# First tile of an embedding-interaction kernel: identity products before two transposes, eight gathers without waits, K's second load issued with the first

## The chip, the cores and the metric

One of the eight cores of one Trainium2 chip runs the kernel. The metric is device time in microseconds; three runs of the kernel before gave 458.48, 459.31 and 459.61 us, median 459.31.

## The reference, cut to what matters

1024 samples with 32 categorical fields each. Each field has its own table of 64-wide float32 rows; `ids` picks a row per sample and field. For every pair of fields i < j (496 pairs) a 64 x 64 matrix K of that pair joins the two rows to one number; the 496 numbers and 16 dense features go through a small network:

```
e = stack([tbl_f[ids[:, f]] for f in range(32)], axis=1)      # 1024 x 32 x 64
z = einsum('bne,hne,bnh->bn', e[:, ROW], K, e[:, COL])         # 496 pairs (ROW < COL)
h = concatenate([z, dense_ctx], axis=1)                        # 1024 x 512
h = maximum(h @ W_top1 + b_top1, 0)                            # 512 -> 512
h = maximum(h @ W_top2 + b_top2, 0)                            # 512 -> 256
y = h @ W_top3                                                 # 256 -> 1
```

Everything is float32.

## The kernel before, in words

The samples are cut into 8 tiles of 128 (`TILES`), and each tile into 32 blocks (`NB`), each of up to 16 pairs. A block is three steps. TensorE (PE) multiplies transposed embeddings with K into a slot `u_ps` of PSUM (`block_u`; there are three slots); VectorE (DVE) multiplies that with the other field's rows (`multiply`); and the products are summed over 64 numbers. There are two kinds of blocks, in an order written out by hand ("SSSTTSSS..."). In a straight block (S) the samples are on the partitions: PE line 577, DVE line 502, the sums by ScalarE (ACT, line 404) and DVE (line 511). In a turned block (T) K is the stationary operand and the samples are in the columns: PE line 570, DVE line 484, the sums by PE against a pattern `pick_sb` (line 591). Blocks 0, 1 and 2 are straight, 3 and 4 turned.

The rows of the tables are fetched by GpSimd (POOL), one indirect DMA per field and tile (line 363, "gather"), into `emb`. PE transposes them in parts (`turn_part`, line 555) into a PSUM slot, and DVE copies the result to `emb_t` (`copy_turned`, line 471). In the first tile there are seven parts (`FIRST_PARTS`): part 0 is fields 0 to 7, part 1 fields 8 to 11, part 2 fields 12 to 15, and so on by fours. `FIRST_TURN_AT` puts the transposes of part 1 in front of block 2 and those of part 2 in front of block 4. PE, DVE and ACT each work strictly in their written order; for example DVE's copy of part 2 stands behind its product of block 3.

POOL's gathers of the first tile write into fresh memory. `FIRST_GATHERS` nevertheless gives some of them a wait (line 353): gather 10 for DVE's copy of part 0, 12 for the product of block 0, 14 for that of block 1, 16 for the copy of part 1, 18 for the product of block 2, 20 for that of block 3.

K (8 MB) is read from memory once, in 16 loads of two blocks each, by SP (line 381). Each load has a semaphore, for which PE waits at the first tile's blocks (line 564). SP issues load 0 at once, then waits until part 0 is gathered (line 379) and issues loads 1, 2 and 3; loads 4 and 5 follow when part 1 is gathered, 6 and 7 when part 2 is, and so on. The dense features and the network's weights follow K in SP's queue.

The network of tile t runs on PE, ACT and DVE between the blocks of tile t + 1; `side_ps` is its PSUM bank, which nothing uses in the first 23 blocks of the first tile. Gathers of tile t + 1 run during tile t, each with a wait for a step of the tile before.

Of the kernel before, what the change touches and what calls it, by code (L numbers as in the profile page):

```python
# [14 lines left out]
P = 128  # L15
# [83 lines left out]
def parts_of(t):  # L99

    return (FIRST_PARTS, SECOND_PARTS)[t] if t < 2 else PARTS


def part_of(parts, n):
# [19 lines left out]
    ("u", 0), ("u", 1), ("u", 3), ("pick", 15), ("u", 4), ("u", 5), ("u", 6), ("u", 8), ("mlp", 0)]  # L124


FIRST_GATHERS = {10: ("turn", 0), 12: ("u", 0), 14: ("u", 1), 16: ("turn", 1), 18: ("u", 2), 20: ("u", 3),
                 21: ("turn", 2), 22: ("u", 4), 23: ("u", 5), 24: ("u", 6), 25: ("turn", 3), 26: ("u", 7),
                 27: ("u", 8), 28: ("u", 9), 29: ("turn", 4), 30: ("u", 10), 31: ("u", 11)}
SECOND_GATHERS = [  # L130
# [69 lines left out]
K_WITH_PART = [4, 6, 8, 10, 12, 14, 16]  # L200

FIRST_TURN_AT = {0: 0, 2: 1, 4: 2, 7: 3, 10: 4, 16: 5, 21: 6}
EARLY_TURN_AT = 27
FIRST_EARLY_TURN_AT = 28
# [14 lines left out]
def slot_uses():  # L221

    uses = []
    for t in range(TILES):
        for n in range(NB):
            if t == 0 and n in FIRST_TURN_AT:
                uses.append(("turn", 0, FIRST_TURN_AT[n]))
            uses.append(("u", t, n))
# [15 lines left out]
def turned(t, n):  # L244

    return SLOT_USE["turn", t, part_of(parts_of(t), n)] + 1
# [19 lines left out]
def build(nc, ids, tables, k_pairs, dense, w1, b1, w2, b2, w3, ident, pick, out):  # L266
    with ExitStack() as ctx:
        def sb(name, shape, dt=F32):
            return ctx.enter_context(nc.sbuf_tensor(name, shape, dt))
# [19 lines left out]
        id_sb = sb("id_sb", [P, P])  # L289
# [4 lines left out]
        side_ps = ctx.enter_context(nc.psum_tensor("side_ps", [P, 4, P], F32))  # L294
# [44 lines left out]
        def _(pool):  # L339
            pool.wait_ge(first_ids_loaded, 16)  # L340
            for t in range(TILES):
                if t == 1:
                    pool.wait_ge(ids_loaded, 16)
                for f in range(FIELDS):
                    part = next(p for p, (_, stop) in enumerate(parts_of(t)) if f < 2 * stop)
                    arrived = (first_gathered, second_gathered)[t][part] if t < 2 else gathered[t % EMBS][part]

                    if t == 0 and f in FIRST_GATHERS or t == 1 and f < len(SECOND_GATHERS):
                        kind, at = SECOND_GATHERS[f] if t else FIRST_GATHERS[f]
                        if kind == "pick":  # L350
# [17 lines left out]
        @block.sync  # L368
        def _(sp):
            by_tile = ids.rearrange("(t p) f -> p t f", p=P)  # L370
            sp.dma_start(ids_sb[:, 0], by_tile[:, 0]).then_inc(first_ids_loaded, 16)
            sp.dma_start(id_sb[:], ident).then_inc(id_loaded, 16)
            sp.dma_start(ids_sb[:, 1:], by_tile[:, 1:]).then_inc(ids_loaded, 16)
            c = 0
            for p, stop in enumerate(K_WITH_PART):
                while c < stop:
                    if c == 1 or (c > 1 and c == K_WITH_PART[p - 1]):
                        first, last = FIRST_PARTS[p]
                        sp.wait_ge(first_gathered[p], 16 * 2 * (last - first))
                    cols = slice(K_AT[c * K_PER_LOAD], K_AT[min((c + 1) * K_PER_LOAD, NB)])  # L380
                    sp.dma_start(k_sb[:, cols], k_pairs[:, cols]).then_inc(k_loaded[c], 16)
                    c += 1
            sp.dma_start(pick_sb[:], pick).then_inc(pick_loaded, 16)
            for t in range(TILES):
                sp.dma_start(h0[t][:, STRAIGHT:], dense[bass.ts(t, P), :]).then_inc(dense_loaded, 16)
            sp.dma_start(w1_sb[:], w1.rearrange("(c p) n -> p c n", p=P)).then_inc(weights_loaded, 16)
            sp.dma_start(w2_sb[:], w2.rearrange("(c p) n -> p c n", p=P)).then_inc(weights_loaded, 16)
            sp.dma_start(w3_sb[:], w3).then_inc(weights_loaded, 16)
            sp.dma_start(b1_sb[:], b1).then_inc(weights_loaded, 16)
            sp.dma_start(b2_sb[:], b2).then_inc(weights_loaded, 16)  # L390
            for t in range(TILES):
                sp.wait_ge(y_copied, t + 1)
                sp.dma_start(out[:, bass.ts(t, P)], y_row[:, bass.ts(t, P)]).then_inc(stored, 16)
            sp.wait_ge(stored, 16 * TILES)
# [69 lines left out]
        def _(dve):  # L464
            def copy_turned(t, part):
                at = SLOT_USE["turn", t, part]
                dve.wait_ge(slot_filled, at + 1)
                first, last = parts_of(t)[part]

                turned_half = u_ps[at % USLOTS][:].rearrange("p (h m b) -> p m h b", h=HALVES, b=P // 2)  # L470
                nc.vector.tensor_copy(emb_t[t % 2][:, first:last, :].rearrange("p m (h b) -> p m h b", h=HALVES),  # L471
                                      turned_half[:, :last - first]).then_inc(slot_emptied, 1)
# [42 lines left out]
            for t in range(TILES):  # L515
                for n in range(NB):
                    if t == 0 and n in FIRST_TURN_AT:
                        copy_turned(0, FIRST_TURN_AT[n])
                    multiply(t, n)
# [17 lines left out]
        def _(pe):  # L537
# [6 lines left out]
            def turn_part(t, part):  # L544
                first, stop = parts_of(t)[part]
                if t < 2:
                    pe.wait_ge((first_gathered, second_gathered)[t][part], 16 * 2 * (stop - first))
                else:
                    pe.wait_ge(gathered[t % EMBS][part], 16 * 2 * (stop - first) * (t // EMBS))
                u = slot_free(SLOT_USE["turn", t, part])  # L550
                for m in range(first, stop):
                    for half in range(HALVES):
                        rows = slice(half * P // 2, (half + 1) * P // 2)
                        at = half * BANK + (m - first) * P // 2
                        done = nc.tensor.transpose(u[:, at:at + P // 2],  # L555
                                                   emb[t % EMBS][rows, 2 * m * EMBED:(2 * m + 2) * EMBED],
                                                   id_sb[rows, rows])
                done.then_inc(slot_filled, 1)

            def block_u(t, n):  # L560
                pe.wait_ge(slot_emptied, turned(t, n))
                u = slot_free(SLOT_USE["u", t, n])
                if t == 0:
                    pe.wait_ge(k_loaded[n // K_PER_LOAD], 16)
                if TURNED[n]:
                    (m, _, _), = BLOCKS[n].lower
                    for d in range(LOW):
                        for half in range(HALVES):
                            rows = slice(half * EMBED, (half + 1) * EMBED)
                            done = nc.tensor.matmul(  # L570
                                u[:, half * BANK + d * P:half * BANK + (d + 1) * P],
                                k_sb[rows, K_AT[n] + d * P:K_AT[n] + (d + 1) * P],
                                emb_t[t % 2][rows, m], start=True, stop=True)
                else:
                    for half, m, s, w in BLOCKS[n].pieces():
                        rows = slice(half * EMBED, (half + 1) * EMBED)
                        done = nc.tensor.matmul(  # L577
                            u[:, half * BANK + s * EMBED:half * BANK + (s + w) * EMBED], emb_t[t % 2][rows, m],
                            k_sb[rows, K_AT[n] + s * EMBED:K_AT[n] + (s + w) * EMBED], start=True, stop=True)
                done.then_inc(slot_filled, 1)  # L580
# [96 lines left out]
            for t in range(TILES):  # L677
                if t == 1:
                    pe.wait_ge(weights_loaded, 80)
                    pe.wait_ge(dense_loaded, 16 * TILES)  # L680
                for n in range(NB):
                    if t == 0 and n in FIRST_TURN_AT:
                        turn_part(0, FIRST_TURN_AT[n])
                    block_u(t, n)
                    if t > 0:
                        if n == LATE_SPREAD_AT:
                            late_spread(t - 1)
                        if n == HIDDEN1_AT:
                            hidden1(t - 1, 0)
                        if n == LATE_HIDDEN1_AT:  # L690
                            hidden1(t - 1, 1)
                        if n == HIDDEN2_AT:
                            hidden2(t - 1)
                        if n in own_turns(t):
                            turn_part(t, own_turns(t)[n])
                    if n == SUMS_AT:
                        if t == 0:
                            pe.wait_ge(pick_loaded, 16)
                        sums(t)
                    if n == LATE_SUMS_AT:  # L700
                        late_sums(t)
                    if early_turn(t, n):
                        turn_part(t + 1, 0)
                    if n == (SPREAD_AT if t + 1 < TILES else LAST_SPREAD_AT):
                        pick_sums(t, 2 * PORTION, 3 * PORTION)
# [59 lines left out]
```

## Time and profile before

| | |
|---|---|
| three runs, median | 459.31 us |
| profiled execution | 460.42 us, of it span 458.6 us |
| PE busy | 397.9 us, 87% of the span |
| DVE busy | 358.7 us, 78% |
| ACT busy | 319.5 us, 70% |
| POOL busy | 241.7 us, 53% |

A busy share is the time in which an engine worked on at least one instruction, divided by the span. A record is one instruction as the profiler saw it; a float32 matmul leaves two of them on PE and two weight loads on PEld. In the timelines neighbouring instructions of one kind are merged: a row gives their start, the time from the first start to the last end, their line and their count, and in brackets the idle time ahead and what ended it.

### The profile page before, as it was taken

Reading aid. Unit: us, or ns where it says so; the run is one execution under the profiler, and the core shown is the slowest. Engines: PE = TensorE matmul, PEld = TensorE weight load, DVE = VectorE, ACT = ScalarE, POOL = GpSimd, SP = SyncE. Lnnn points to the kernel's source line nnn. Section 1 sums busy time; section 2 is a strip of 40 time slices with the busy share of each in tenths; the row PEclk is TensorE's granted clock in tenths of the full one; section 3 lists DMA queues with packets and bytes.
Section 4 is the critical chain, followed back from the end, with each engine's and each line's share of the span. In section 5 each row is a group of like instructions: output and inputs, shape, how many; then the busy total and the mean of one; then the engine's idle time right before and its main releaser. Section 6 shows DMA issues by size and latency. Waiting matters only on the chain.

```text
span 458.6 us, 13206 instructions
## 1 busy us (share of the span) xinstructions
PE 397.9 (87%) x4464; PEld 290.8 (63%) x4464; DVE 358.7 (78%) x512; ACT 319.5 (70%) x2887; POOL 241.7 (53%) x260
## 2 busy tenths in 40 slices
PE   0537868699998999999989999999999999999996
PEld 0324635567766676667756686668676786668775
DVE  0327765579988989888888889888888989899981
ACT  1236645379684987688776897588796878589863
POOL 6655553546655655556555556555655656551000
PEclk9978888799999999999999999999999999999999
DMA  3565570101111111111111111111111111110000
GB/s 74 164 226 159 159 212 16 19 17 25 22 22 22 25 22 22 23 21 25 24 22 22 20 25 24 23 21 26 21 24 22 25 21 23 22 24 9 2 2 1
DMA packets 14563, 19.25 MB, mean 42 GB/s; under 512 B 7192, under 2 KB 7840, under 8 KB 14496
## 3 DMA queue, kind: packets, MB, share of 16 engines
q0 software_dynamic: 8192, 8.40, 9.9%
q1 hardware_dynamic: 6304, 10.00, 6.9%
q8 instruction: 36, 0.59, 0.5%
q14 instruction: 31, 0.25, 0.2%
HBM read 18.39 MB, written 0.00 MB: 40 GB/s over the span
## 4 chain that ended last, share of the span: by engine, by line
PE 81%; DVE 7%; issue 6%; another core or an unknown queue 2%; POOL 2%; DMA 2%; ACT 1%; DVEq 0%
PE u_ps L570 29%; PE u_ps L577 23%; PE side_ps L591 14%; PE side_ps L625 6%; DVE prod_t L484 3%; PE side_ps L636 3%; PE u_ps L555 3%; DVE prod_s L502 2%; POOL emb L363 2%; DMA emb<-tbl,ids_sb 1%; PE u_ps L657 1%; PE side_ps L649 1%; DVE emb_t L471 1%; PE side_ps L617 1%
## 5 line engine op out<-in xcount | busy, mean ns | idle before, releaser
L404 ACT ACTIVATE prod_s<-prod_s 128x64 f32<-128x64 f32 x1408 | 294.8, 342 | 123.6 <-DVE prod_s L502 65.9
L363 POOL DMA_INDIRECT emb<-tbl,ids_sb x256 | 241.5, 943 | 173.4 <-PE u_ps L570 51.2
L404 ACT ACTIVATION_READ_ACCUMULATOR prod_s<-prod_s 128x1 f32 x1408 | 273.9, 256 | 6.9 <-issue 6.7
L484 DVE TENSOR_TENSOR prod_t<-u_ps,emb_t 128x1024 f32<-128x1024 f32 x128 | 156.0, 1219 | 47.9 <-remote 19.5
L570 PEld LDWEIGHTS u_ps<-emb_t,k_sb 64*128 64x128 f32 x2048 | 134.7, 193 | 60.4 <-issue 27.1
L502 DVE TENSOR_TENSOR prod_s<-u_ps,emb 128x512 f32<-128x512 f32 (+4 forms) x224 | 151.7, 721 | 21.9 <-PE u_ps L577 18.0
L570 PE MATMUL u_ps<-emb_t,k_sb 64*128 64x128 f32 x2048 | 148.6, 285 | 19.2 <-issue 7.4
L577 PE MATMUL u_ps<-k_sb,emb_t 64*128 64x512 f32 (+5 forms) x704 | 134.8, 498 | 12.8 <-DVE prod_t L484 6.7
L577 PEld LDWEIGHTS u_ps<-k_sb,emb_t 64*128 64x128 f32 x704 | 64.4, 195 | 39.3 <-issue 19.1
L591 PE MATMUL side_ps<-prod_t,pick_sb 128*32 128x256 f32 x1024 | 69.2, 389 | 2.1 <-issue 2.0
L511 DVE TENSOR_REDUCE h<-prod_s 128x4 f32<-128x256 f32 x128 | 52.3, 409 | 0.0
L591 PEld LDWEIGHTS side_ps<-prod_t,pick_sb 128*32 128x32 f32 x1024 | 35.9, 111 | 24.2 <-issue 8.3
L471 DVE COPY emb_t<-u_ps 128x512 f32<-128x512 f32 (+2 forms) x29 | 21.5, 740 | 20.4 <-PE u_ps L555 19.2
L555 PE MATMUL u_ps<-id_sb,emb 64*128 64x64 f32 x256 | 16.2, 240 | 20.6 <-DMA emb<-tbl,ids_sb 17.0
L625 PE MATMUL side_ps<-h_t,w_sb 128*128 128x128 f32 x224 | 29.5, 282 | 2.2 <-issue 2.2
L555 PEld LDWEIGHTS u_ps<-id_sb,emb 64*128 64x128 f32 x256 | 12.5, 146 | 29.5 <-issue 23.9
L625 PEld LDWEIGHTS side_ps<-h_t,w_sb 128*128 128x128 f32 x224 | 26.6, 191 | 4.2 <-issue 2.2
L636 PE MATMUL side_ps<-h_t,w_sb 128*128 128x128 f32 x112 | 14.4, 281 | 0.0
L636 PEld LDWEIGHTS side_ps<-h_t,w_sb 128*128 128x128 f32 x112 | 13.0, 191 | 0.8
L418 ACT ACTIVATE h_t<-side_ps,b_sb 128x128 f32<-128x128 f32 x28 | 9.8, 642 | 0.0
L413 ACT ACTIVATE h_t<-side_ps 128x512 f32<-128x512 f32 x7 | 6.1, 876 | 0.0
L649 PE MATMUL side_ps<-h_t,w_sb 128*1 128x128 f32 x32 | 4.8, 271 | 0.5 <-DVE h_t L534 0.5
(23 smaller groups left out, 34.1 us busy)
## 6 DMA issues: line engine op xcount, KB each, us to landing
k_sb<-k_pairs SPq DMA_DIRECT2D x9, 512.0 KB, 4.2
emb<-tbl,ids_sb POOLq DMA_INDIRECT x256
k_sb<-k_pairs SPq DMA_DIRECT2D x6, 480.0 KB
w_sb<-w SPq DMA_DIRECT2D x1, 1024.0 KB
w_sb<-w SPq DMA_DIRECT2D x1, 512.0 KB
k_sb<-k_pairs SPq DMA_DIRECT2D x1, 448.0 KB, 4.3
h<-dense SPq DMA_DIRECT2D x8, 8.0 KB
out<-y_row SPq DMA_DIRECT2D x8, 0.5 KB
```

Of the source, the lines that this page charges most:

```text
L363: nc.gpsimd.indirect_dma_start(emb[t % EMBS][:, f * EMBED:(f + 1) * EMBED], None, tables[f], bass.IndirectOffsetOnAxis(ap=ids_sb[:, t, f:f ...
L404: done = nc.scalar.activation(slot, slot, ACT.Copy, accum_out=acc_ps[:, t % 2, column:column + 1])
L471: nc.vector.tensor_copy(emb_t[t % 2][:, first:last, :].rearrange("p m (h b) -> p m h b", h=HALVES), turned_half[:, :last - first]).then_in ...
L484: done = nc.vector.tensor_tensor(prod_t[at % TRING][:].rearrange("p (h x) -> p h x", h=HALVES), u, low.unsqueeze(1).to_broadcast([P, HALVE ...
L502: done = nc.vector.tensor_tensor(product[:, :, cols], u[:, :, cols], low, ALU.mult)
L511: nc.vector.tensor_reduce(h0[t][:, column:column + ON_DVE], product[:, cols].rearrange("p (n e) -> p n e", e=EMBED), AX_X, ALU.add,).then_ ...
L555: done = nc.tensor.transpose(u[:, at:at + P // 2], emb[t % EMBS][rows, 2 * m * EMBED:(2 * m + 2) * EMBED], id_sb[rows, rows])
L570: done = nc.tensor.matmul(u[:, half * BANK + d * P:half * BANK + (d + 1) * P], k_sb[rows, K_AT[n] + d * P:K_AT[n] + (d + 1) * P], emb_t[t ...
L577: done = nc.tensor.matmul(u[:, half * BANK + s * EMBED:half * BANK + (s + w) * EMBED], emb_t[t % 2][rows, m], k_sb[rows, K_AT[n] + s * EMB ...
L591: done = nc.tensor.matmul(side_ps[quad:quad + QUAD, :T_CHUNKS].rearrange("p c b -> p (c b)"), pick_sb[:, 30 - 2 * place:62 - 2 * place], p ...
L625: done = nc.tensor.matmul(side_ps[:, m], w1_sb[:, c, m * P:(m + 1) * P], h0_t[:, c], start=(c == 0), stop=(c == 3))
L636: done = nc.tensor.matmul(side_ps[:, m], w2_sb[:, c, m * P:(m + 1) * P], h1_t[:, c], start=(c == 0), stop=(c == 3))
```

## The change

Three edits, all in the first tile.

- In front of the transposes of part 1 and of part 2, ahead of the wait for their gathers, PE runs eight products of half of the identity matrix (64 rows) with itself into `side_ps`; nobody reads the result.
- Gathers 10 to 17 have no wait. Gather 18 waits for the copy of part 1, gather 19 for the product of block 2; gather 20 and those behind it wait as before.
- K's load 1 is issued directly behind load 0; SP's wait for part 0's gathers now stands before load 2.

```diff
-FIRST_GATHERS = {10: ("turn", 0), 12: ("u", 0), 14: ("u", 1), 16: ("turn", 1), 18: ("u", 2), 20: ("u", 3),
+FIRST_GATHERS = {18: ("turn", 1), 19: ("u", 2), 20: ("u", 3),
                  21: ("turn", 2), 22: ("u", 4), 23: ("u", 5), 24: ("u", 6), 25: ("turn", 3), 26: ("u", 7),
...
+WARM_BEFORE = {1: 8, 2: 8}
...
-                    if c == 1 or (c > 1 and c == K_WITH_PART[p - 1]):
+                    if c == 2 or (c > 2 and c == K_WITH_PART[p - 1]):
                         first, last = FIRST_PARTS[p]
                         sp.wait_ge(first_gathered[p], 16 * 2 * (last - first))
...
+            def stay_warm(count):
+
+                half = slice(0, P // 2)
+                for _ in range(count):
+                    nc.tensor.matmul(side_ps[:, 0], id_sb[half], id_sb[half], start=True, stop=True)
...
                     if t == 0 and n in FIRST_TURN_AT:
+                        stay_warm(WARM_BEFORE.get(FIRST_TURN_AT[n], 0))
                         turn_part(0, FIRST_TURN_AT[n])
```

## Rows read from the trace of the kernel before

**Rows 1.** The page, part 4: the chain that ended last, by engine.
```profile
PE 81%; DVE 7%; issue 6%; another core or an unknown queue 2%; POOL 2%; DMA 2%; ACT 1%; DVEq 0%
```

**Rows 2.** Windows: stretch, length, busy us (instructions) by engine, PEclk, DMA share, GB/s.
```profile
0.00:14.20 14.20, 0.00 (x0) 0.00 (x0) 0.00 (x0) 1.28 (x1) 8.83 (x13) 1.00 0.29 65
14.20:25.60 11.40, 8.12 (x46) 5.33 (x46) 5.37 (x10) 4.71 (x43) 7.46 (x8) 1.00 0.75 247
25.60:31.20 5.60, 0.34 (x4) 0.20 (x4) 0.00 (x0) 1.86 (x14) 2.91 (x4) 0.73 0.66 207
...
98.00:149.00 51.00, 48.60 (x566) 35.93 (x564) 44.34 (x64) 38.69 (x357) 29.44 (x33) 1.00 0.12 22
```

**Rows 3.** Timeline of POOL: start, us, line, operation, idle before and its releaser.
```profile
2.83 1.08 POOL L363 DMA_INDIRECT emb<-tbl,ids_sb  x1 [2.39 <-DMA ids_sb<-ids]
...
14.20 0.94 POOL L363 DMA_INDIRECT emb<-tbl,ids_sb  x1 [0.30 <-issue]
...
19.75 0.94 POOL L363 DMA_INDIRECT emb<-tbl,ids_sb  x1 [1.59 <-issue]
...
28.48 0.94 POOL L363 DMA_INDIRECT emb<-tbl,ids_sb  x1 [0.30 <-issue]
```

**Rows 4.** Timeline of PE, first tile.
```profile
14.28 0.69 PE L555 MATMUL u_ps<-id_sb,emb 64*128 64x64 f32 x8 [14.28 <-DMA emb<-tbl,ids_sb]
15.75 3.56 PE L577 MATMUL u_ps<-k_sb,emb_t 64*128 64x192 f32 x14 [0.78 <-DVE emb_t L471]
20.93 0.47 PE L555 MATMUL u_ps<-id_sb,emb 64*128 64x64 f32 x4 [1.61 <-DMA emb<-tbl,ids_sb]
21.93 2.08 PE L577 MATMUL u_ps<-k_sb,emb_t 64*128 64x512 f32 x4 [0.52 <-DVE emb_t L471]
23.79 1.53 PE L570 MATMUL u_ps<-emb_t,k_sb 64*128 64x128 f32 x16
...
33.21 2.08 PE L570 MATMUL u_ps<-emb_t,k_sb 64*128 64x128 f32 x16 [6.48 <-DVE emb_t L471]
...
40.47 1.16 PE L570 MATMUL u_ps<-emb_t,k_sb 64*128 64x128 f32 x16 [0.92 <-DVE emb_t L471]
41.47 1.03 PE L577 MATMUL u_ps<-k_sb,emb_t 64*128 64x512 f32 x4
```

**Rows 5.** The chain of waits in order of time: start, us, what.
```profile
11.70 2.38 DMA emb<-tbl,ids_sb
17.21 3.23 DMA emb<-tbl,ids_sb
25.60 5.66 another core or an unknown queue
107.53 1.98 PE side_ps L625 x16
```

**Rows 6.** DVE: one row of its waits (us in total, times, longest), then its timeline.
```profile
DVE prod_t L484 <- remote: 19.5, 5, 5.7
31.28 1.22 DVE L484 TENSOR_TENSOR prod_t<-u_ps,emb_t 128x1024 f32<-128x1024 f32 x1 [5.68 <-remote]
35.34 1.23 DVE L484 TENSOR_TENSOR prod_t<-u_ps,emb_t 128x1024 f32<-128x1024 f32 x1 [2.18 <-issue]
72.39 1.23 DVE L484 TENSOR_TENSOR prod_t<-u_ps,emb_t 128x1024 f32<-128x1024 f32 x1 [3.12 <-remote]
```

**Rows 7.** Timeline of POOL around 62 to 70 us.
```profile
62.37 0.94 POOL L363 DMA_INDIRECT emb<-tbl,ids_sb  x1 [2.75 <-DVE prod_t L484]
...
69.91 0.94 POOL L363 DMA_INDIRECT emb<-tbl,ids_sb  x1 [0.30 <-issue]
```

**Rows 8.** Timelines of ACT and PE around 71 us.
```profile
70.79 0.16 ACT L404 ACTIVATION_READ_ACCUMULATOR prod_s<-prod_s 128x1 f32 x1 [0.45 <-issue]
...
71.52 0.26 ACT L404 ACTIVATE prod_s<-prod_s 128x64 f32<-128x64 f32 x1 [0.35 <-issue]
...
71.53 0.38 PE L591 MATMUL side_ps<-prod_t,pick_sb 128*32 128x256 f32 x1 [0.32 <-issue]
```

## The prediction

> **What bounds the kernel now.** I read the chain of waits first. PE carries 81% of it [rows 1], so from the second tile on the kernel is a PE program; the change touches only the first tile, so what counts there is where PE stands still. The windows say where: from 14.20 to 25.60 PE is busy 8.12 of 11.40 us, and from 25.60 to 31.20 0.34 of 5.60 us, with DVE at nothing at all [rows 2]. The chain puts a 5.66 us wait without a known releaser there [rows 5]: DVE's first product of a turned block (I call it T0) starts at 31.28, although its PE block began at 23.79 and took 1.53 us [rows 4, 6].
>
> What stands beside that wait is POOL. Its gathers need 1.247 us each when nothing holds them (19.75 to 28.48 are eight in a row, seven intervals) [rows 3]. DVE has five such waits, 19.5 us together, all on line 484, the longest 5.7 us [rows 6]. At the two that I show, POOL has a row of gathers without a pause behind it, and DVE goes on 1.9 us (28.48 + 0.94 to 31.28) and 1.5 us (69.91 + 0.94 to 72.39) after the last one ends [rows 3, 6, 7]. In the second no K load is in flight, and ScalarE, which needs nobody there, starts something only after 0.7 us (70.79, 71.52), and PE starts its next record together with it, at 71.53 [rows 8]. So I read it as a hold-up: some 6 us of unbroken gathering beside working engines (19.75 to 25.60; 62.37 to about 69) slow PE, DVE and ScalarE to a crawl until POOL pauses [rows 3, 5, 7, 8].
>
> The clock matters too. The column shows 1.00 before 25 us, but four records of 512 columns took 2.08 us at 21.93 and 1.03 us at 41.47 [rows 4]: PE starts at the 1.2 GHz level. It rose within the block at 23.79, after PE had worked since 20.93 with one short gap, and the window of the stall averages 0.73 [rows 2, 4]; the block at 33.21 again took 2.08 us against 1.16 at 40.47.
>
> **Gathers 10 to 17.** Four waits go (gathers 10, 12, 14, 16); 18 now waits for part 1's copy instead of block 2's product, 19 for block 2's product, 20 for T0 as before. Gather 17 starts at 14.20 + 8 x 1.247 = 24.18 and ends at 25.12, against 26.92 before (28.48 + 0.94 is the end of 19; two less) [rows 3]. Part 1's last gather (11) starts at 16.69 instead of 17.21. It landed 3.23 us after its start with three K loads beside it, and the last of part 0 2.38 us after its start without any [rows 5]: it now lands between 19.1 and 19.9, against 20.44. The K loads of parts 1 and 2 are issued behind these landings and move with them. What is late next is not data but the engines: POOL now has no pause from 2.83 to 25.12, where it had pauses, the longest 1.59 us before 19.75 [rows 3].
>
> **K's second load.** It leaves SP about 0.5 us behind the first and lands before part 0's gathers, which end at 14.08 (11.70 + 2.38) [rows 5]; the DMA engines are 0.29 busy up to 14.20 [rows 2]. Block 2's PE work waited for part 1 and its copy, not for this load, so I take 0; it leaves two loads instead of three behind part 0, which is inside the bounds of part 1 above. Cover lost, it would cost part of one gather's landing, under 1 us.
>
> **Identity products.** Eight fp32 products of 128 columns are 16 records. None is in the trace; the nearest row is 16 records of 128 columns in 1.98 us at 107.53 [rows 5], in a stretch with a granted clock of 1.00, 2.4 GHz [rows 2]; so 3.96 at 1.2 GHz. Below these ends lies only the block form that runs both halves of the rows side by side (1.16 us) [rows 4], which this can't: all eight use one half. They stand ahead of the wait for the gathers. The first eight start when block 1 ends, 15.75 + 3.56 = 19.31 [rows 4]; alone they would end at 21.3 to 23.3, where part 1's transposes began at 20.93. The second eight follow block 3.
>
> **Sum (main case: the hold-up comes earlier).** The engines work from 14.28 beside gathers without a pause; about 6 us later, at 20, the crawl sets in. PE has done 3 of the 16 records. POOL can't go past gather 17, since part 1 isn't turned, so it pauses at 25.12 and the engines go on 1.7 us later (mean of 1.9 and 1.5), at 26.8. At one record per 0.71 us PE did 9 more meanwhile; 4 are left, at 0.25 us, 1.0. Before, from part 1's transposes (20.93) to the point where DVE was ready for T0 (25.60) were 4.67 us [rows 4, 5]. T0 then starts at 26.8 + 1.0 + 4.67 = 32.5, 1.2 later than 31.28, with no second hold-up, as gathers 18, 19 and 20 each wait for something.
>
> Second eight: before, block 4 started 1.93 us after T0 (33.21 less 31.28). Now PE ends block 3 0.3 before T0 (25.32 against 25.60), and block 4 needs 1.98 more, transposes (0.47 at 1.2 GHz, half of it at 2.4) and the copy with its way there and back (20.93 + 0.47 to 21.93: 0.53) [rows 4]: 2.45 after T0, so 0.5 later; at 1.2 GHz the 1.98 and the transposes double, 4.7, 2.7 later. I take 0.5: PE has then worked from 26.8 on, longer than it had before its rise at 24. Against that, block 4 takes 1.16 instead of 2.08 us [rows 4], and the blocks behind it shorten as well; but what DVE has to gain there is its idle time, 2.18 us before 35.34 [rows 6], and I take 1.2 of it, block 4's 0.92 and a third more (ends 0 and 1.6). Sum: 1.2 + 0.5 - 1.2 = 0.5 us later. The profiled execution took 460.42 us (span 458.6), the median of the three runs is 459.31, 1.1 less; so 460.9 for the profiled one and **459.8 us** as the median. Its own range: if the crawl begins only once part 1 is turned (23 to 24), POOL goes on to gather 18 and pauses at 26.4, the engines resume at 28.1 with block 2, and T0 starts near 30.5 to 31.8, which with the other two terms gives -1.5; its upper end is +2.2, with the gain at the end left out. That is 457.8 to 461.5.
>
> **Rivals.**
> - *No hold-up while the gathers run ahead (faster).* For it: PE's eight transposes at 14.28 and block 0 behind them ran undisturbed although POOL had then issued ten gathers without a pause. Against it: they overlapped with only 0.86 us of that row. PE ends the first eight at about 22.3 with a rise on the way, blocks 2 and 3 take 1.03 and 1.16 behind a copy, and T0 starts at 25.5, 5.8 earlier. If the run to gather 19 (ends 27.6) still holds DVE up, it starts at 29.3, 2.0 earlier. With the 0.5 of the second eight: 1.5 to 5.3 us gained, middle 3.4, **455.9 us**. It decides from T0 before 29.5. The Trainium skill, page "SBUF — State Buffer", section "Who interferes with whom", speaks for this: by it PE and ACT never wait for another engine's access, and a vector instruction with at most one SBUF operand doesn't contend with GpSimd; POOL's gathers then couldn't be the cause, and the time would be this rival's. ScalarE's starts every 0.7 us [rows 8] are what makes me doubt that here.
> - *The identity products themselves (slower).* One mechanism: both sets run at 1.2 GHz or at the crawl's pace, in PE's order ahead of work that could go. If the crawl begins at 19.3, six records are left at 26.8 (1.5), T0 starts at 33.0, 1.7 later; the second set at 1.2 GHz adds 2.7, and nothing comes back: +4.4, **463.7 us**. It decides from block 4 starting later than 37. For it: the clock needed PE's work from 15.75 to about 24 to rise. Against it: PE's gaps are filled now.
> - *The stall is not POOL's (no change).* If the wait at 25.60 has another cause and ends where it did, everything ahead of it hides: T0 at 30.5 to 31.3, 0 to 0.8 gained, **458.9 us**. For it: the profile names no releaser. Against it: the distance to POOL's last gather.
>
> **How the numbers follow.** Main case 0.36, no hold-up 0.34, identity products 0.18, stall of another cause 0.12. A measurement of this kernel can tell about 0.3%, 1.4 us, from no change. The main case is mostly inside that (0.25 of its 0.36, 0.08 slower, 0.03 faster), the fourth nearly so (0.09, 0.03 faster), the second nearly all faster (0.32), the third all slower: faster 0.38, same 0.36, slower 0.26. The range takes in the main case whole and cuts the last tenth off either side: 455.0 to 463.0.
>
> **What would show it.** Right: POOL's gathers without a pause up to 25.1 and a pause there; ScalarE at 0.7 us per start between 20 and 27; T0 at 32.5; block 4 at 1.16 us. Wrong: T0 before 29.5, or ScalarE undisturbed up to 25 us; then POOL's row of gathers doesn't hold up engines in the way I read it. A first tile that is shorter by more than 6 us, or a changed second tile, would overthrow the whole reading.

## The result: 0.7% slower

The changed kernel takes 462.1 us (median of 10 runs), the kernel before, run beside it, 459.01 (median of 10): ratio 1.0067, 95% interval 1.0047 to 1.0086. That is 3.1 us slower, where the forecast was no change (0.5 us slower); 462.1 lies inside the range of 455.0 to 463.0.

Windows of the kernel before, cut where PE begins the second layer of the first network (PE line 636 before, 643 after; the network of tile 0, which runs between the blocks of tile 1). Columns as in [rows 2].

```profile
0.00:122.01 122.01, 81.92 (x773) 58.57 (x773) 69.49 (x105) 63.07 (x555) 67.25 (x75) 0.89 0.36 102
122.01:458.60 336.59, 315.98 (x3694) 232.26 (x3692) 289.20 (x408) 256.48 (x2332) 174.45 (x185) 1.00 0.11 20
```

The same cut in the changed kernel, after the two stretches of the first tile that [rows 2] shows.

```profile
14.20:25.60 11.40, 7.88 (x42) 6.83 (x42) 1.91 (x4) 1.19 (x12) 8.49 (x9) 1.00 0.64 204
25.60:31.20 5.60, 1.22 (x4) 0.71 (x6) 1.81 (x4) 2.87 (x29) 0.94 (x1) 1.00 0.58 187
...
0.00:125.18 125.18, 86.30 (x805) 64.91 (x805) 69.42 (x105) 62.13 (x555) 67.24 (x75) 0.95 0.35 100
125.18:462.20 337.02, 315.99 (x3694) 232.28 (x3692) 289.11 (x408) 256.83 (x2332) 174.47 (x185) 1.00 0.11 20
```

Of the 3.60 us by which the spans differ (462.20 against 458.60), 3.17 lie ahead of the cut and 0.43 behind it, with the same instruction counts behind it. So what the change costs, it costs in this first quarter. In its first tile DVE and ScalarE are what changed: from 14.20 to 25.60 they worked 1.91 and 1.19 us, where [rows 2] has 5.37 and 4.71 (the third and fourth pair). PE kept its 8 us, of which some 3.2 are now identity products.

DVE in the changed kernel (start, us, line, operation, idle time ahead and what ended it):

```profile
15.01 0.69 DVE L472 COPY emb_t<-u_ps 128x512 f32<-128x512 f32 x1 [15.01 <-PE u_ps L556]
23.16 1.22 DVE L503 TENSOR_TENSOR prod_s<-u_ps,emb 128x256 f32<-128x256 f32 x3 [7.46 <-issue]
28.11 1.16 DVE L503 TENSOR_TENSOR prod_s<-u_ps,emb 128x128 f32<-128x128 f32 x2 [3.74 <-remote]
...
33.81 1.22 DVE L485 TENSOR_TENSOR prod_t<-u_ps,emb_t 128x1024 f32<-128x1024 f32 x1 [0.16 <-PE u_ps L577]
...
40.04 1.22 DVE L485 TENSOR_TENSOR prod_t<-u_ps,emb_t 128x1024 f32<-128x1024 f32 x1 [2.18 <-PE u_ps L577]
...
90.75 1.22 DVE L485 TENSOR_TENSOR prod_t<-u_ps,emb_t 128x1024 f32<-128x1024 f32 x1 [5.37 <-remote]
```

The profile writes "remote" or "issue" where it names no releaser: at "remote" something that it does not see ended the wait, at "issue" it sees nothing that the engine waited for. The long wait of [rows 5] and [rows 6] is no longer in front of T0 (33.81, only 0.16 us of waiting). It has moved ahead, onto DVE's very first products: 7.46 us before block 0's and 3.74 before block 1's. T0 itself is 2.53 us later than the 31.28 of [rows 6], the next turned product 4.70 later than its 35.34.

POOL beside it, first and last of the unbroken gathers and the next:

```profile
14.20 0.94 POOL L364 DMA_INDIRECT emb<-tbl,ids_sb  x1 [0.30 <-issue]
...
24.19 0.94 POOL L364 DMA_INDIRECT emb<-tbl,ids_sb  x1 [0.30 <-issue]
30.20 0.94 POOL L364 DMA_INDIRECT emb<-tbl,ids_sb  x1 [5.07 <-DVE emb_t L472]
```

PE, to be read beside [rows 4]:

```profile
19.11 3.19 PE L565 MATMUL side_ps<-id_sb 64*128 64x128 f32 x14
...
29.98 2.08 PE L584 MATMUL u_ps<-k_sb,emb_t 64*128 64x512 f32 x4 [7.04 <-DVE emb_t L472]
...
33.56 3.19 PE L565 MATMUL side_ps<-id_sb 64*128 64x128 f32 x14
...
37.91 2.08 PE L577 MATMUL u_ps<-emb_t,k_sb 64*128 64x128 f32 x16 [0.53 <-DVE emb_t L472]
```

Two things are to be seen. The first identity set ran from 19.11 at an even 0.21 us per record beside POOL's gathers; PE was not slowed, it then stood 7.04 us for DVE's copy of part 1. And both sets and block 4 took the durations of the 1.2 GHz level: from T0 to block 4 it is now 4.10 us (33.81 to 37.91), 1.93 before.

### The profile page after: what moved, and what is told of

It reads as the page before. It is cut to its first block, busy times and chain, and to the rows that moved or that the text cites. A ratio compares the mean times of both kernels' runs of the same rounds, so it can differ in the third digit from the quotient of the medians.

```text
span 462.2 us, 13270 instructions
## 1 busy us (share of the span) xinstructions
PE 402.3 (87%) x4496; PEld 297.2 (64%) x4496; DVE 358.5 (78%) x512; ACT 319.0 (69%) x2887; POOL 241.7 (52%) x260
## 4 chain that ended last, share of the span: by engine, by line
PE 80%; issue 7%; DVE 6%; DMA 3%; POOL 2%; another core or an unknown queue 2%; ACT 1%
PE u_ps L577 28%; PE u_ps L584 24%; PE side_ps L598 13%; PE side_ps L632 6%; PE side_ps L643 3%; PE u_ps L556 3%; DVE prod_t L485 2%; DVE prod_s L503 2%; DMA emb<-tbl,ids_sb 2%; POOL emb L364 2%; DVE emb_t L472 1%; PE u_ps L664 1%; PE side_ps L656 1%; PE side_ps L565 1%
## 5 line engine op out<-in xcount | busy, mean ns | idle before, releaser
L584 PE MATMUL u_ps<-k_sb,emb_t 64*128 64x512 f32 (+6 forms) x704 | 135.9, 501 | 19.6 <-DVE emb_t L472 8.6
L598 PE MATMUL side_ps<-prod_t,pick_sb 128*32 128x256 f32 x1024 | 66.6, 382 | 1.6 <-issue 1.6
L598 PEld LDWEIGHTS side_ps<-prod_t,pick_sb 128*32 128x32 f32 x1024 | 34.9, 109 | 22.4 <-issue 5.7
L565 PEld LDWEIGHTS side_ps<-id_sb 64*128 64x128 f32 x32 | 7.2, 330 | 0.6 <-issue 0.6
L565 PE MATMUL side_ps<-id_sb 64*128 64x128 f32 x32 | 7.2, 416 | 0.0
```

The source lines that it names most:

```text
L584: done = nc.tensor.matmul(u[:, half * BANK + s * EMBED:half * BANK + (s + w) * EMBED], emb_t[t % 2][rows, m], k_sb[rows, K_AT[n] + s * EMB ...
L598: done = nc.tensor.matmul(side_ps[quad:quad + QUAD, :T_CHUNKS].rearrange("p c b -> p (c b)"), pick_sb[:, 30 - 2 * place:62 - 2 * place], p ...
```

## The experiments

They ran in three groups, each on another chip, with the kernel before at 466.74, 467.33 and 460.17 us beside them; so ratios are compared, not times. The spans show where these chips differ: behind the cut used above the kernels of the first two groups take 341.9 to 342.6 us, those of the third 336.5 to 337.4.

My theory (H): gathers 1.25 us apart without a pause hold DVE up until POOL pauses, and the change let POOL run on earlier and longer. Rivals: the identity products in PE's order are what cost (I); the stall has nothing to do with POOL (N). A side question (R): whether products over half of the 128 rows bring the clock up at all.

### The three parts of the change alone

`e1_gathers_only`: the new table of waits, nothing else.

```diff
-FIRST_GATHERS = {10: ("turn", 0), 12: ("u", 0), 14: ("u", 1), 16: ("turn", 1), 18: ("u", 2), 20: ("u", 3),
+FIRST_GATHERS = {18: ("turn", 1), 19: ("u", 2), 20: ("u", 3),
```

> Only the edit of the gathers: 10 to 17 without waits, 18 and 19 with new ones; no identity products, K as before. Theory H (a row of gathers without a pause holds DVE up): POOL issues from 2.8 to 25.1 us without a pause, DVE's first products start at 23 us or later instead of 18.3, as in the changed kernel; the first turned product starts at 33 to 34 us (31.3 before, 33.8 changed), block 4 follows 2 us after it, at 35 to 36 (33.2 before, 37.9 changed): 2 us longer than before. Theory I (the identity products alone cost the 3 us): first products at 18.3, no change of the time or a gain up to 2 us.

Measured: ratio 1.0046 (1.0029 to 1.0063). DVE in its trace, then PE:

```profile
24.69 1.22 DVE L502 TENSOR_TENSOR prod_s<-u_ps,emb 128x256 f32<-128x256 f32 x3 [8.99 <-remote]
28.26 1.16 DVE L502 TENSOR_TENSOR prod_s<-u_ps,emb 128x128 f32<-128x128 f32 x2 [2.35 <-remote]
...
33.96 1.23 DVE L484 TENSOR_TENSOR prod_t<-u_ps,emb_t 128x1024 f32<-128x1024 f32 x1 [0.16 <-PE u_ps L570]
```

```profile
35.90 1.16 PE L570 MATMUL u_ps<-emb_t,k_sb 64*128 64x128 f32 x16 [1.77 <-DVE emb_t L471]
```

Without a single identity product DVE's first products wait 8.99 and 2.35 us, and T0 comes at 33.96, as in the whole change. From T0 to block 4 it is 1.94 us, as before. So the moved hold-up is the gathers' doing, and the 2.2 us between T0 and block 4 are the second identity set's. They do not last: without any identity product this kernel reaches the cut at 125.70, the whole change at 125.18, and the other three edits by themselves, on this chip, at 123.86, 122.24 and 122.22.

`e2_identity_only`: the two sets as in the change (64 rows), with the old waits and K as before.

```diff
+                        stay_warm(WARM_BEFORE.get(FIRST_TURN_AT[n], 0))
                         turn_part(0, FIRST_TURN_AT[n])
```

> Only the two sets of eight identity products, over 64 rows as in the change. Theory H: PE ends the first set at about 22.6 us (1.2 GHz), 1.7 us later than the transposes of part 1 began; POOL's gathers 16 to 19 move back by about that, and so do the end of the hold-up and the first turned product (32 to 33 us). The second set lies in the hold-up, where PE has nothing to do, and costs nothing: 1 to 1.5 us longer than before. Theory I: all of the change's 3 us. A third reading, that the clock rises early because PE is kept busy: blocks 2 and 3 at 2.4 GHz and no loss.

Measured: ratio 1.0017 (1.0005 to 1.0030). The clock had risen by about 19.2 here, and both sets ran at 2.4 GHz, blocks 2 and 3 behind the first set as well (1.13 and 1.06 us):

```profile
18.94 1.87 PE L565 MATMUL side_ps<-id_sb 64*128 64x128 f32 x14
...
23.80 1.95 PE L565 MATMUL side_ps<-id_sb 64*128 64x128 f32 x16
...
33.91 2.08 PE L577 MATMUL u_ps<-emb_t,k_sb 64*128 64x128 f32 x16 [6.68 <-DVE emb_t L472]
```

The second set ended at 25.75, inside the stall, and cost nothing there; block 4, behind 6.68 us of standing, was back at 2.08. The expectation's third reading, an earlier clock and no loss, got its clock, but a small loss was left.

`e3_identity_full`: the same with all 128 rows.

```diff
-                half = slice(0, P // 2)
...
-                    nc.tensor.matmul(side_ps[:, 0], id_sb[half], id_sb[half], start=True, stop=True)
+                    nc.tensor.matmul(side_ps[:, 0], id_sb[:], id_sb[:], start=True, stop=True)
```

> Only the identity products, but over all 128 rows; the same number, the same columns, the same places. In the changed kernel PE worked without a gap from 15.8 to 23 us and still took 2.08 us for the four records of block 2 at 30 us, so its clock had not risen. Theory R (products over half the rows don't make the clock rise): here the clock is up by 24 us at the latest, and the records of block 2 and 3 show it (1.0 us and 1.2 us), the first set ends up to 1 us earlier than in the run over 64 rows. Theory S (the rows are nothing to it): all durations as in the run over 64 rows. For the time both give within 1 us of that run.

Measured: 1.0014 (0.9998 to 1.0030), no different from `e2_identity_only`, though block 4 ran at 2.4 GHz. DVE, then PE:

```profile
25.83 0.42 DVE L472 COPY emb_t<-u_ps 128x256 f32<-128x256 f32 x1 [3.82 <-remote]
...
33.79 0.42 DVE L472 COPY emb_t<-u_ps 128x256 f32<-128x256 f32 x1 [2.77 <-remote]
```

```profile
34.27 1.16 PE L576 MATMUL u_ps<-emb_t,k_sb 64*128 64x128 f32 x16 [2.09 <-DVE emb_t L472]
```

DVE's hold-up stands in yet another place, in front of the copies of parts 1 and 2 (3.82 and 2.77 us), and block 4 at 1.16 us starts later than the 33.21 of [rows 4]. So a small shift of the work puts the hold-up on another instruction.

`e4_k_only`: K's second load with the first.

```diff
-                    if c == 1 or (c > 1 and c == K_WITH_PART[p - 1]):
+                    if c == 2 or (c > 2 and c == K_WITH_PART[p - 1]):
```

> Only K's second load moved forward. All theories: the time of before, within 0.5 us; part 1's gathers land 0.3 to 1 us earlier (20.4 before), the wait of 5.7 us at 25.6 us stays.

Measured: 1.0011 (0.9998 to 1.0025). With one K load fewer behind part 0, part 1's transposes start at 19.53 (20.93 in [rows 4]); the 1.4 us are lost at once, since DVE's copy waits behind its first products, which were held 3.54 us.

The three add up to 0.74% (0.46, 0.17, 0.11), against 0.67% for the whole: of 459 us, 2.1, 0.8 and 0.5, the last inside its error. By these figures (I) explains about a quarter and (H) the larger part; the intervals of `e1_gathers_only` and of the whole change overlap, so a cost of the identity products on top of the gathers is not told from nothing.

### The clock

`e5_early_half` and `e6_early_full`: the kernel before with 20 identity products ahead of part 0, where PE has nothing to do; over 64 rows in the one, over all 128 in the other.

```diff
+WARM_BEFORE = {0: 20}
```

> The kernel before with twenty identity products over 64 rows (40 records) in front of part 0's transposes, where PE otherwise waits until 14.2 us, and none elsewhere. Theory R (products over half the rows don't make the clock rise): the records keep a distance of 0.21 us from the first to the last, and block 0 runs as before, 3.56 us with block 1. Theory S (rows don't matter): the distance halves on the way, block 0 and 1 take 1.9 to 2.3 us. The time: within 1 us of before by both, since the gathers set the pace there.

> The same over all 128 rows. Both theories: the distance of the records halves before the last one, and blocks 0 and 1 take 1.9 to 2.3 us together if the clock stays up over the wait for part 0. Only by theory R does this differ from the run over 64 rows. The time: within 1 us of before.

Measured: 1.0021 (1.0005 to 1.0038) and 1.0011 (0.9990 to 1.0031). PE of the half:

```profile
3.60 8.90 PE L565 MATMUL side_ps<-id_sb 64*128 64x128 f32 x40 [3.60 <-DMA id_sb<-ident]
```

PE of the full kernel:

```profile
3.52 7.12 PE L564 MATMUL side_ps<-id_sb 128*128 128x128 f32 x40 [3.52 <-DMA id_sb<-ident]
13.96 0.46 PE L556 MATMUL u_ps<-id_sb,emb 64*128 64x64 f32 x8 [3.33 <-DMA emb<-tbl,ids_sb]
17.62 3.57 PE L583 MATMUL u_ps<-k_sb,emb_t 64*128 64x192 f32 x14 [3.19 <-DVE emb_t L472]
```

Two windows of it (columns as in [rows 2]):

```profile
8.60:12.50 3.90, 2.04 (x18) 1.84 (x17) 0.00 (x0) 0.00 (x0) 2.94 (x4) 1.00 0.12 25
...
17.60:21.30 3.70, 3.57 (x14) 2.33 (x14) 1.29 (x4) 0.51 (x5) 2.17 (x3) 0.50 0.56 212
```

Forty records of half the rows took 8.90 us, 0.22 each on the mean, and the transposes behind them 0.69 as in [rows 4]: the 1.2 GHz level throughout. Forty of all rows took 7.12, the last 18 of them 2.04 us, 0.11 each, and the transposes 0.46: the 2.4 GHz level from about 8.6 on. By block 0 it was gone again (granted clock 0.50, 3.57 us), and the time is no better. As a rule (R) doesn't hold: in `e9_after_paced` below the clock rose in the course of a set of half rows (2.34 us, where the changed kernel took 3.19). Both kernels lost time in a place that I had not thought of: block 0 came some 2 us later (17.6 against the 15.75 of [rows 4]), behind a DVE copy that was held without a releaser.

### The pause

`e7_pause`: the kernel before, in which POOL fills 128 x 384 numbers of scratch (0.43 us) and waits for that ahead of gathers 8 to 31 of tile 0 and the first 23 of tile 1. Nothing else changes.

```diff
+                    if t == 0 and f >= 8 or t == 1 and f < len(SECOND_GATHERS):
+                        nc.gpsimd.memset(rest_sb[:], 0.0).then_inc(rested, 1)
+                        rests += 1
+                        pool.wait_ge(rested, rests)
```

> The kernel before, and POOL clears a scratch tile of 384 columns ahead of each gather from the ninth of the first tile to the 23rd of the second, and waits for that: a gather then takes some 1.6 to 2 us instead of 1.25, as in the later tiles on average. Theory H (a row of gathers without a pause holds up the other engines): DVE's waits without a releaser (19.5 us before, five) shrink below 8 us, the first turned product starts at 26 to 28 us instead of 31.3, and the kernel is 5 to 15 us shorter. Rival K (K's loads or something else at the start holds DVE up): the waits stay, and the later gathers make it 0 to 5 us longer.

Measured: ratio 0.9835 (0.9815 to 0.9855), 1.65% faster than the kernel before. POOL's gathers stand 1.65 us apart while the pauses last. DVE:

```profile
17.50 1.22 DVE L509 TENSOR_TENSOR prod_s<-u_ps,emb 128x256 f32<-128x256 f32 x3 [1.96 <-issue]
19.16 1.16 DVE L509 TENSOR_TENSOR prod_s<-u_ps,emb 128x128 f32<-128x128 f32 x2 [0.44 <-PE u_ps L584]
...
24.56 1.23 DVE L491 TENSOR_TENSOR prod_t<-u_ps,emb_t 128x1024 f32<-128x1024 f32 x1 [0.22 <-PE u_ps L577]
...
100.02 1.15 DVE L509 TENSOR_TENSOR prod_s<-u_ps,emb 128x128 f32<-128x128 f32 x2 [3.46 <-remote]
```

POOL, from its last pause on:

```profile
88.60 0.43 POOL L367 MEMSET rest_sb<- 128x384 f32 x1
...
98.05 0.94 POOL L370 DMA_INDIRECT emb<-tbl,ids_sb  x1 [0.30 <-issue]
101.17 0.94 POOL L370 DMA_INDIRECT emb<-tbl,ids_sb  x1 [2.18 <-remote]
```

T0 comes at 24.56, 6.7 us ahead of [rows 6], with 0.22 us of waiting and a releaser that the profile names. Up to the last pause at 88.60 DVE has no "remote" wait at all, and its longest with "issue" is the 1.96 us in front of block 0; then eight gathers follow each other without a pause (89.30 to 98.05), and the next product is held for 3.46 us and goes on at 100.02, 1.0 us after the last of them ends. The same trace so shows both sides. Making POOL do more, and its gathers later, makes the kernel faster: (N) is out. The waits that are left without a releaser sum to 9.5 us of "remote", more than the 8 that I had expected, all behind the last pause; T0 came earlier than the 26 to 28 of the expectation. K's loads, the rival named there, are not needed for a hold-up either: in the kernel before DVE waits 5.36 us up to 87.20, when the DMA engines are 0.13 busy.

`e8_landing`: instead of the fill, POOL waits ahead of every third gather until the one before has landed.

```diff
+                    if (t == 0 and f >= 8 or t == 1 and f < len(SECOND_GATHERS)) and f > 0 and f % 3 == 2:
...
+                        pool.wait_ge(landed, 16 * (f - 2 * parts_of(t)[q][0]))
```

> The kernel before, and POOL waits ahead of every third gather of the same stretch until the gather before it has landed: never more than three without a pause, each pause 1.5 to 3 us. Theory H: the same as the run with the scratch tile, a little less, as a landing behind a K load takes over 3 us: DVE's waits without a releaser below 8 us, 3 to 12 us shorter. Rival K: no gain, 0 to 6 us longer.

Measured: ratio 1.0321 (1.0300 to 1.0343), slower. The hold-up is gone from the first products here too (17.40 and 19.09, as in `e7_pause`), but the rows now come late:

```profile
23.07 0.48 PE L559 MATMUL u_ps<-id_sb,emb 64*128 64x64 f32 x4 [4.01 <-DMA emb<-tbl,ids_sb]
```

So a second kind of spacing, without any fill, frees DVE's first products as well. It doesn't free DVE everywhere: a "remote" wait of 3.21 us comes at 84.46, beside three gathers in a row (79.95 to 83.39), so the row need not be long. And it brings the rows late: PE waits 50.1 us for them in all, 17.0 before, which costs more than the hold-up; (H) had led me to expect 3 to 12 us less, and the kernel is 15 us longer.

### The change with pauses

`e9_after_paced`: the whole change and the pauses of `e7_pause`. `e10_gathers_paced`: the new table of waits and the pauses.

> The changed kernel with a pause of POOL (a fill of 128 x 384 numbers of scratch, 0.43 us, and the wait for it) ahead of gathers 8 to 31 of tile 0 and the first 23 of tile 1, so that gathers stand 1.65 us apart and not 1.25. If gathers without a pause hold DVE up: the hold-up goes, DVE's first products start near 17.6 and 19.2, T0 between 26 and 28 (24.56 in the paced kernel before, and the first identity set pushes part 1 by about 2 us), block 4 pays for the second set at 1.2 GHz, about 2 us; ratio to the kernel before 0.987 to 0.994, that is 2 to 4 us slower than the kernel before with the same pauses (0.9835). If the change was slow because of the identity products and K's second load alone: no better than unpaced, 1.005 to 1.009.

> The gathers' part of the change alone (10 to 17 without waits) with the same pauses. If the missing pause and not the missing waits is what cost: same as the kernel before with pauses, 0.982 to 0.986, T0 near 24.6. If running ahead itself costs (rows that land beside K's loads): 0.988 or more, T0 later than 26.

Measured: 0.9856 (0.9817 to 0.9894) and 0.9861 (0.9822 to 0.9900). For the first I had expected 0.987 to 0.994; it is better than that, and neither differs from `e7_pause`. DVE of the first, then PE:

```profile
17.66 1.22 DVE L510 TENSOR_TENSOR prod_s<-u_ps,emb 128x256 f32<-128x256 f32 x3 [1.96 <-PE u_ps L591]
...
24.96 1.22 DVE L492 TENSOR_TENSOR prod_t<-u_ps,emb_t 128x1024 f32<-128x1024 f32 x1
```

```profile
19.10 2.34 PE L572 MATMUL side_ps<-id_sb 64*128 64x128 f32 x14
...
24.17 1.95 PE L572 MATMUL side_ps<-id_sb 64*128 64x128 f32 x16
27.39 0.47 PE L563 MATMUL u_ps<-id_sb,emb 64*128 64x64 f32 x4 [1.27 <-DMA emb<-tbl,ids_sb]
28.39 2.08 PE L584 MATMUL u_ps<-emb_t,k_sb 64*128 64x128 f32 x16 [0.53 <-DVE emb_t L479]
```

With the pauses the change costs nothing that can be measured. The eight gathers without waits are no trouble in themselves, the missing pauses are. And the identity sets are covered: the first puts T0 0.4 us later (24.96 against 24.56), the second ends at 26.12, before part 2's rows let the transposes start at 27.39. My 2 us for each set were a misreading: in the unpaced change the second set cost 2.2 because the rows of part 2 were already there when it ran.

### How long a pause, and where

`e11_pause_short`: as `e7_pause`, with a fill of 128 x 128 numbers (0.23 us; gathers 1.45 us apart). `e12_pause_tile0`: the long pause in tile 0 alone.

```diff
-        rest_sb = sb("rest_sb", [P, 384])
+        rest_sb = sb("rest_sb", [P, 128])
```

```diff
-                    if t == 0 and f >= 8 or t == 1 and f < len(SECOND_GATHERS):
+                    if t == 0 and f >= 8:
```

> The kernel before with a third of the pause: a fill of 128 x 128 numbers, estimated at 0.15 to 0.2 us, gathers about 1.35 to 1.5 us apart. If the hold-up eases with the length of the pause: about half of the gain, ratio 0.988 to 0.994, T0 between 26 and 29. If any break in the row is enough: as with the long pause, 0.982 to 0.986, T0 near 24.6. If a break this short does nothing: 0.998 to 1.003, T0 near 31.

> The kernel before with the long pause in tile 0 alone. If each hold-up costs in its own place: the first tile gains as with all pauses (T0 near 24.6), the wait of 3.1 us at 72 us in the second tile comes back, ratio 0.986 to 0.992. If the first tile's gain is the whole: 0.983 to 0.985.

Measured: 0.9949 (0.9928 to 0.9971) and 0.9940 (0.9915 to 0.9966). DVE of the short pause, then of the long pause in tile 0:

```profile
25.86 1.23 DVE L491 TENSOR_TENSOR prod_t<-u_ps,emb_t 128x1024 f32<-128x1024 f32 x1 [0.27 <-PE u_ps L577]
...
41.29 1.22 DVE L491 TENSOR_TENSOR prod_t<-u_ps,emb_t 128x1024 f32<-128x1024 f32 x1 [3.63 <-remote]
...
83.79 1.23 DVE L491 TENSOR_TENSOR prod_t<-u_ps,emb_t 128x1024 f32<-128x1024 f32 x1 [5.60 <-remote]
```

```profile
25.23 1.23 DVE L491 TENSOR_TENSOR prod_t<-u_ps,emb_t 128x1024 f32<-128x1024 f32 x1 [0.16 <-PE u_ps L577]
...
64.16 1.23 DVE L509 TENSOR_TENSOR prod_s<-u_ps,emb 128x1024 f32<-128x1024 f32 x1 [4.47 <-remote]
...
82.98 1.23 DVE L491 TENSOR_TENSOR prod_t<-u_ps,emb_t 128x1024 f32<-128x1024 f32 x1 [5.37 <-remote]
```

The short pause eases the hold-up but does not end it: T0 is nearly as early as with the long one, and waits of 3.63 and 5.60 us come up further on; about a third of the gain is left, where I had expected a half (0.988 to 0.994). For the pause in tile 0 alone I had expected 0.986 to 0.992: the first tile does gain its 6 us at T0, but the gathers of tile 1, unpaced, which POOL runs beside the later blocks of tile 0, hold DVE for 4.47 and 5.37 us. (My expectation placed that stretch in the second tile; only its gathers belong there.) The cut (the second layer of the first network) shows the order: 117.44 with the pause in tile 0 alone, 118.55 with the short one, 115.26, 115.11 and 114.98 in `e7_pause`, `e9_after_paced` and `e10_gathers_paced`, 122.01 before.

## Why the prediction missed

The measured 462.1 us lie inside the stated range by the range's width: they are above the 457.8 to 461.5 of the main case itself, and "slower" had the smallest of the three chances, 0.26. By its own steps:

- **POOL's row: right.** Gathers without a pause up to 25.12 were predicted; the last ends at 25.13 (24.19 + 0.94), with 5.07 us of pause behind it.
- **The onset of the hold-up: wrong.** "About 6 us later, at 20, the crawl sets in", for PE, DVE and ScalarE together. Nothing crawled in that stretch. DVE was held from its first product on: it was free at 15.70, and in the paced kernels that product starts at 17.5 to 17.7, so some 5.5 of the 7.46 us are hold-up. PE ran its first identity set untouched. ScalarE had nothing to do until DVE's product at 23.16 was done, and then started a pair of instructions every 0.2 us (24.41 to 26.34), not one every 0.7. Nor does DVE go on only when POOL pauses: the product at 23.16 came through while POOL's gathers went on to 25.13. Ahead of the prediction I had a rule that spoke against the crawl: the Trainium skill, page "SBUF — State Buffer", section "Who interferes with whom", by which PE and ACT never wait for another engine's access. On PE this stretch agrees (0.21 us per record from 19.11 on); another, shown below, has PE standing beside gathers. By the same section a vector instruction with at most one SBUF input does not contend with GpSimd outside the two-port modes, which tensor_tensor does not have. These products, one input in PSUM and one in SBUF, waited 7.46 and 3.74 us beside the gathers, and 1.96 and 0.44 with pauses between them. Whether it is their access that waits is not shown, but the conclusion that I had drawn, that gathers then could not be the cause, is overturned by the measurement, and the rival that went with it (455.9 us) fell.
- **The resumption: mis-sized.** Predicted 26.8, 1.7 us after POOL's last gather; DVE's second product started at 28.11, 3.0 us after it. The 5.67 us from there to T0 came out as 5.70 by luck, as they hold other work than I had counted: no identity record was left over, while block 2 ran at 1.2 GHz behind a product and a copy that I had as done. T0 was 2.53 us late instead of 1.2.
- **The second identity set: mis-sized.** I took 0.5 of the ends 0.5 and 2.7, because PE would have been at work since 26.8 and at 2.4 GHz. It had stood until 29.98, and the set ran at 1.2 GHz: 2.17 (4.10 less 1.93) at block 4, which by the cut are no longer to be seen (`e1_gathers_only`).
- **The clock's gain of 1.2: did not come.** Block 4 took 2.08 us, not 1.16. What came back, came later, beside the gathers of tile 1: from the turned product at 72.39 [rows 6] to the one at 87.20 it was 14.81 us before, from 77.53 to 90.75 it is 13.22 after, with hold-ups of 5.36 and 5.37 us in both. That is one wait for PE, in front of the third turned product of the stretch: 1.82 us before, 0.23 after. The 4.70 us of the turned product behind T0 were 5.14 at 77.53, 3.55 at 90.75 and 3.17 at the cut.
- **K's second load: right at no gain**, 0.11% and not told from nothing.

The sum, term by term: predicted 1.2 + 0.5 - 1.2 = 0.5; measured 2.53 + 2.17 - 1.53 = 3.17, and 0.43 behind the cut. The 1.53 is what remains, not block 4's gain; that it lies near 1.2 is luck. Of the rivals, "no hold-up" and "not POOL's" have fallen to `e1_gathers_only` and `e7_pause`. "The identity products" passed its mark (block 4 at 37.91, later than 37) by its second half alone; run by itself that edit cost 0.17%.

What stays open: how POOL's gathers hold DVE. The profile puts the waits down to "remote" or "issue", and the runs show that pauses between the gathers end or shrink them, not whether a signal to DVE, its instruction or its operands are what is late. It is not DVE alone that is late. PE in the kernel before, beside the six gathers from 78.39 to 85.56:

```profile
83.29 0.27 PE L570 MATMUL u_ps<-emb_t,k_sb 64*128 64x128 f32 x1 [0.32 <-issue]
84.03 0.28 PE L555 MATMUL u_ps<-id_sb,emb 64*128 64x64 f32 x2 [0.47 <-issue]
85.43 0.28 PE L555 MATMUL u_ps<-id_sb,emb 64*128 64x64 f32 x2 [1.13 <-issue]
86.85 0.49 PE L555 MATMUL u_ps<-id_sb,emb 64*128 64x64 f32 x4 [1.14 <-issue]
```

One or two records start per 0.7 or 1.4 us there, and ScalarE starts at 83.98, 84.70 and 85.41 in the same steps, until DVE's product comes at 87.20. So the crawl of all three engines that the prediction read from [rows 8] is seen again, and a cause that concerned DVE alone would not explain it; why PE was spared at 19.11 in the changed kernel is not known. Nor is the spacing the only condition: in `e5_early_half` and `e6_early_full` the first ten gathers ran as before, but DVE's first copy started at 16.93 and 16.88, against 15.01 before. Open too is why the clock rose at 19.2 in `e2_identity_only` and not in the changed kernel, with the same work on PE up to there.

## What to carry to other kernels

A wait without a releaser on one engine, beside another that works without a pause, is worth one experiment that makes the second engine slower: here 0.43 us of pause in front of each of 47 gathers gave 1.65%, where no reordering without pauses gained anything, and it turned the whole change from 0.67% slower into part of a kernel 1.4% faster than before. Waits that look needless may be the pauses that something else lives on. And work added "in a gap" costs by what its end delays in that run, a stall here, late rows there: cost it at both clock levels, and behind the stall as well as inside it.

## What was not expected of the hardware

- Beside a row of indirect gathers 1.25 us apart DVE's first product waited 8.99 us (`e1_gathers_only`), with pauses 1.96; at 1.45 us apart "remote" waits of up to 5.60 were left, at 1.65 us none (`e7_pause`, up to the end of its pauses).
- PE and ScalarE can be late beside the gathers too: one or two records of PE per 0.7 or 1.4 us from 83.29 to 86.85 in the kernel before.
- Forty records of TensorE over 64 rows stayed at the durations of the 1.2 GHz level for 8.90 us, while the same forty over 128 rows came to the 2.4 GHz level on the way. The granted-clock column reads 1.00 from 8.60 to 12.50 in both; there the durations tell the level.
- Block 4's level went with the time in neither sense: 1.16 us at ratios of 1.0046 and 1.0014, 2.08 us at 1.0017 and 0.9856.
